# Expert tiles of a mixture layer as one stream across the borders of token groups

## The edit

The tiles are numbered as one stream: `x_turn(n)` is `n`, and the transposes, first layers, GELUs and loads of rows run ahead of the second layers without regard to the groups. Only the first tile of all is opened apart. A row load whose place, eight tiles ahead, would come in a step up to that of its group's scatter is put off to the start of the step after the scatter (`load_deferred`); for the second group that is no tile, for the third tiles 78 to 80, for the fourth tiles 117 to 122.

```diff
         def x_turn(n):
-            return n // TILES * (TILES + 2) + n % TILES
+            return n
+
+        def loaded_late(m):
+            g = m // TILES
+            scatter_step = -1 if g == 0 else g * GROUP - 2
+            if m < XT:
+                return 0
+            return scatter_step + 1 if tile_step[m - XT] <= scatter_step else None
...
         # SyncE
-            def open_group(k, at):
-                for n in step_tiles.get(k, [])[at:at + 1]:
-                    if n % TILES == 0:
-                        for m in range(XT):
-                            load_rows(n + m)
+            def load_deferred(k):
+                for m in range(NTILES):
+                    if loaded_late(m) == k:
+                        load_rows(m)
 
             def tile_rows(k, at):
                 for n in step_tiles.get(k, [])[at:at + 1]:
-                    s = n % TILES
                     store_tile(n)
-                    if s + XT < TILES:
+                    if n + XT < NTILES and loaded_late(n + XT) is None:
                         load_rows(n + XT)
-                open_group(k, at + 1)
...
                 for b in combined_at.get(k - 1, []):
                     if b // GROUP < NG - 1:
                         store(b)
-                open_group(k, 0)
+                load_deferred(k)
...
         # TensorE
             def first_layers(k, at):
                 for n in step_tiles.get(k, [])[at:at + 1]:
-                    if n % TILES + 1 < TILES:
+                    if n + 1 < NTILES:
                         tile_up(n + 1)
 
             def second_layers(k, at):
                 for n in step_tiles.get(k, [])[at:at + 1]:
-                    if n % TILES + 2 < TILES:
+                    if n + 2 < NTILES:
                         tile_turn(n + 2, x_turned)
                     tile_down(n)
-                open_group(k, at + 1)
...
         # ScalarE
             def hidden(k, at):
                 for n in step_tiles.get(k, [])[at:at + 1]:
-                    if n % TILES + 1 < TILES:
+                    if n + 1 < NTILES:
                         gelu(n + 1)
 
             def turned_rows(k, at):
                 for n in step_tiles.get(k, [])[at:at + 1]:
-                    copy_turn(y_turn(n), slice(0 if n % TILES + 2 < TILES else 1, 2))
-                open_group(k, at + 1)
+                    copy_turn(y_turn(n), slice(0 if n + 2 < NTILES else 1, 2))
```

More of the change, by code:

```diff
@@ L685, in tile_down, with open_tiles @@
                 nc.tensor.matmul(ps_f[:, 1, :], ones_parts[:], b2, start=False, stop=True).then_inc(turn_psum.sem, 1)
-            def open_group(k, at):
-                for n in step_tiles.get(k, [])[at:at + 1]:
-                    if n % TILES == 0:
+            def open_tiles(k):
+                for n in step_tiles.get(k, [])[0:1]:
+                    if n == 0:
                         tile_turn(n, turn_psum)
@@ L846, in _ @@
                 o, n, j, far, routed = k - 1, k + 1, ln_block(k), k + 2, routed_group(k)
-                open_group(k, 0)
+                open_tiles(k)
                 if k == -1:
@@ L1089, in copy_turn @@
                 if e >= FS:
[L1090 to L1094, removed]
+                    n = e - FS
+                    act.wait_ge(hidden_psum.sem, hidden_psum.value(n))
+                    if n >= 2:
+                        act.wait_ge(y_stored.of(n - 2), y_stored.value(n - 2))
                 act.activation(turned[:, e % FS, parts, :], ps_f[:, parts, :], ACT.Copy).then_inc(turn_copied.sem, 1)
```

## The computation

```
xn = layernorm(x)
out = x + attention(xn) + experts(xn)

attention: per token, 8 heads of 16 channels become complex states of q and k,
           three entangling steps mix neighbouring heads; per token an 8 x 8 pattern
           of heads gives 4 softmaxes, which weigh the values; then a projection
experts:   scores = xn @ Wg; the top 2 of 8 experts, softmax of their two scores
           y = sum over the two of gate * (gelu(xn @ W1[e] + b1[e]) @ W2[e] + b2[e])
```

## Baseline

| what | value |
|---|---|
| time, median of 3 runs | 1137.66 us (1126.71 to 1140.32) |
| profiled execution: its own time | 1139.05 us |
| its span in the trace | 1137.3 us |
| TensorE busy with matmuls | 812.4 us (71%) |
| VectorE busy | 732.3 us (64%) |
| ScalarE busy | 734.9 us (65%) |
| GpSimd busy | 466.6 us (41%) |
| mean granted clock of TensorE | 0.87 of full speed |
| chain that ended last, by engine | ScalarE 21%, TensorE 19%, VectorE 15%, issue 12%, GpSimd 11%, DMA 11%, queue of SyncE 7% |

### Profiler output for the unedited kernel

The page is one execution under the profiler, slowest core; times in us unless marked ns, Lnnn a source line. Parts: engine busy times, 40 slices in busy tenths (PEclk is TensorE's granted clock), DMA queues, the critical chain, the costliest instruction groups (busy, mean ns, idle before and its releaser), DMA issues.

```text
span 1137.3 us, 28208 instructions
## 1 busy us (share of the span) xinstructions
PE 812.4 (71%) x10145; PEld 680.0 (60%) x10145; DVE 732.3 (64%) x1310; ACT 734.9 (65%) x1554; POOL 466.6 (41%) x429
## 2 busy tenths in 40 slices
PE   3433189697876778788786888778786887887743
PEld 2221177676665666667675677667675675766641
DVE  5665067587857277577766767677765777675625
ACT  3434078686866577775776867776766786877520
POOL 5016520304751264521674083351763274441155
PEclk9999989898988678788898987989896988898955
DMA  7415526677585647859395867749493957758674
GB/s 251 151 31 124 103 53 137 115 142 125 155 141 116 102 88 141 147 126 126 101 181 122 135 122 140 123 125 123 116 171 91 156 104 142 132 131 124 133 97 97
DMA packets 300712, 143.32 MB, mean 126 GB/s; under 512 B 151651, under 2 KB 278307, under 8 KB 300067
## 3 DMA queue, kind: packets, MB, share of 16 engines
q1 hardware_dynamic: 273699, 80.68, 44.2%
q0 software_dynamic: 12544, 31.48, 10.7%
q10 hardware_dynamic: 14336, 29.37, 9.2%
HBM read 65.28 MB, written 57.28 MB: 108 GB/s over the span
## 4 chain that ended last, share of the span: by engine, by line
ACT 21%; PE 19%; DVE 15%; issue 12%; POOL 11%; DMA 11%; SPq 7%; ACTq 2%; DVEq 1%; POOLq 0%
PE ps_h L668 6%; DVE xy L1506 6%; POOL got L1327 4%; ACT hid L1102 4%; PE ps_f L683 4%; DMA k_rows<-states 3%; PE ps_a L758 2%; DVE xy L1686 2%; POOL sqx L1274 2%; POOL rows_in L1311 2%; POOL xn L1327 2%; SPq L527 2%; ACT sqx L1013 2%; ACT L1102 2%; DMA sqy<-sqx 2%
## 5 line engine op out<-in xcount | busy, mean ns | idle before, releaser
L1274 POOL TENSOR_TENSOR sqx<-sqx,sqy 128x512 f32<-128x512 f32 x64 | 98.0, 1557 | 463.3 <-ACT sqy L1014 365.4
L668 PE MATMUL ps_h<-turned,w_up 128*128 128x128 f32 x1248 | 208.0, 318 | 87.2 <-ACT turned L1095 70.5
L668 PEld LDWEIGHTS ps_h<-turned,w_up 128*128 128x128 f32 x1248 | 180.6, 222 | 122.8 <-ACT turned L1095 92.5
L1102 ACT ACTIVATE hid<-ps_h,w_up 128x128 f32<-128x128 f32 x624 | 180.2, 379 | 80.2 <-PE ps_h L668 52.7
L683 PE MATMUL ps_f<-w_res,hid 128*128 x1248 | 191.8, 303 | 5.5 <-ACT turned L1095 3.3
L683 PEld LDWEIGHTS ps_f<-w_res,hid 128*128 128x128 f32 x1248 | 175.8, 217 | 12.8 <-issue 10.8
L1327 POOL DMA_INDIRECT got<-rows_out,row_of x104 | 118.1, 1135 | 98.7 <-DMA rows_out<-turned 64.2
L1311 POOL DMA_INDIRECT rows_in<-xn,row_of x128 | 132.7, 1036 | 38.6 <-issue 38.3
L758 PE MATMUL ps_a<-k_rows,q_rows 128*32 128x16 f32 x4096 | 101.2, 247 | 43.1 <-DMA k_rows<-states 39.3
L758 PEld LDWEIGHTS ps_a<-k_rows,q_rows 128*32 128x32 f32 x4096 | 98.5, 209 | 45.8 <-DMA k_rows<-states 40.8
L1755 DVE COPY w_up<-w_res 128x516 f32 x156 | 82.7, 547 | 55.8 <-ACT hid L1102 32.3
(11 more groups left out here) (250 smaller groups left out, 1527.1 us busy)
## 6 DMA issues: line engine op xcount, KB each, us to landing
states<-xy ACTq DMA_DIRECT2D x32, 512.0 KB
k_rows<-states SPq DMA_DIRECT2D x128, 128.0 KB
x_tile<-rows_in SPq DMA_DIRECT2D x156, 64.0 KB, 2.8
rows_out<-turned SPq DMA_DIRECT2D x156, 64.0 KB
q_rows<-states SPq DMA_DIRECT2D x128, 64.0 KB
sqy<-sqx POOLq DMA_DIRECT2D x16, 448.0 KB, 4.3
sqy<-sqx POOLq DMA_DIRECT2D x16, 384.0 KB, 3.2
rows_in<-v_rows SPq DMA_DIRECT2D x2, 2496.0 KB, 10.2
```

The lines of the kernel that those rows point to most:

```text
L668: last = nc.tensor.matmul(ps_h[:, c, :], w_up[:, n % WS, c * P:(c + 1) * P], turned[:, x_turn(n) % FS, 0, :], start=True, stop=True)
L1102: act.activation(hid[:, n % 2, c, :], ps_h[:, c, :], ACT.Gelu, bias=w_up[:, n % WS, HID + c:HID + c + 1]).then_inc(hidden_ready.sem, 1)
L1274: pool.tensor_tensor(out_, a, b, op).then_inc(sig.sem, 1)
```

## A guess before measuring

In-order queues were taken to set the time, TensorE and ScalarE standing still at group borders. 14.2 + 6.2 - 2 = 18.4 us off 1137.66 gave 1119 us, between 1107 and 1136 in 8 of 10 cases.

## On the chip

The kernel now needs 1.4% less time.

The changed kernel took 1114.19 us (median of 4 runs, 1110.55 to 1119.8) against 1136.33 us (4 runs, 1126.71 to 1140.32). The ratio of the runs is 0.9859, with a 95% interval of 0.9818 to 0.9899; on 1136.33 us that is 16.0 us less, between 11.5 and 20.7.

The account below looks back on a forecast made before the run.

Parts of the forecast that it names:

- 14.2 at the first border: First inner border between groups: TensorE's 13.23 us idle and 0.94 us of filling an empty pipe go, a gain of 14.2 us.
- 6.2 at the second: Second inner border: three loads move to the step's start; 5.27 us idle and 0.94 us go, a gain of 6.2 us.
- a loss of 2 at the third: Third inner border: the 5.70 us idle goes, about 10 us of waiting come before the pattern; net 2 us lost.
- the filling of the empty pipe: On TensorE at a border, the second transpose follows the first by 0.94 us; counted as gain at the first two borders.
- its strongest case against itself: Pattern 10 us late at third border holds up softmax and state chains; first two gaps become state and gather waits: 1147 us.
- two reasons: At the first border, groups open only after the previous last tile, and sync-queue loads issue late, taking 7.22 us to land.
- about 10: At the third border, us of waiting before the pattern, with rows of the new group landing at about 854 us.

## Looking back

### Why the prediction came out, and which of its terms did not

The kernel fell from 1136.33 to 1114.19 us, by the ratio of the runs 16.0 us (11.5 to 20.7; the two medians lie 22.1 us apart); 1119 us had been predicted, 18.4 us less, from 14.2 at the first border, 6.2 at the second and a loss of 2 at the third. The main cause of the measured gain is the one named: at the first two borders TensorE no longer stands still for rows of the new group. Its gaps of 13.23 and 5.27 us are gone. In a kernel with the first border alone opened anew, that gap is 13.22 us again and steps 3 and 4 take 139.9 us instead of 132.3; in one with the second and third opened anew, the second gap is 4.84 us and steps 7 and 8 take 129.8 us instead of 119.7. The length of a step is taken here from the start of its entangling transposes on TensorE to that of the next step's; unchanged steps differ by up to 5 us from one profile to another.

- **First border: direction right, the term of 14.2 us wrong by what it left out.** Step 3 gained 20.3 us (78.0 to 57.7), more than the 14.2 us of the gap and the filling of the empty pipe. TensorE's granted clock also rose: behind the opening it had been 0.50 for some 10 us, in the stream it was 1.00 in that place, over the step 0.88 instead of 0.80, and the step's matmuls were busy 48.62 us instead of 53.46; 14.2 and these 4.8 are 19.0 us. Then step 4 gave 12 us back (62.5 to 74.6), and 8 us are left. The prediction had no term for who meets the shortened border next. It was ScalarE, which waited 14.00 us for a gather whose start had hardly moved (375.77 to 374.51 us), since the store of the group's last tile stands behind twelve loads of states in SyncE's order. With the weighing of those rows moved later, that wait fell from 13.37 to 2.30 us and step 4 from 72.4 to 65.9, about half of what was given back; that the whole kernel gained by it is not shown (1113.31 to 1109.94 us, with overlapping intervals). With the store put ahead of the loads in the changed kernel the gather started at 363.29 us, yet the wait only halved, to 7.27, and the time was not measurably shorter (1113.34 us). What sets the rest of step 4 was not taken apart. The prediction had named gathers, in its strongest case against itself, as a place where the first two gaps might go; the first went there in part.
- **Why the first gap was there.** The prediction gave two reasons and did not part them: a group is opened only after the last tile of the one before, and SyncE issues the group's loads late. With only the store of the last tile and the eight loads of rows put ahead of the states in the kernel before, the gap fell from 13.23 to 2.56 us and the kernel took 1120.36 us against 1131.27, 9.7 us less, with no stream at all. The place in the queue was most of the gap. Opening anew kept a price of its own in that kernel, 65.2 us for step 3 against 57.7 in the stream: two stops of 2.56 and 0.46 us, and the lower clock behind them. But there step 4 gave nothing back (63.4 us), so that steps 3 and 4 took 128.6 us against the stream's 132.3, a difference that the times do not resolve: 9.7 us less (6.2 to 13.1) here, 12.0 (7.9 to 16.1) with the first border alone as a stream. The order of the queue is told by the store of the group's last tile, too: in the changed kernel it landed 9.13 us after its issue behind the twelve loads, and put ahead of them 1.52 us after it. The Trainium skill, in "DMA: Bandwidth & Descriptors", section "Queues, rings and completion order", says that on each DMA engine the descriptors of a ring are consumed in ring order. These two landings agree with it.
- **Second border: 6.2 us predicted; its step gained 7.2 and the next 4.2.** The first figure fits the idle gap and the empty pipe, as predicted: in three profiles each, with this border opened anew and streamed, the step takes 61.6 and 55.3 us on the mean. In the next step 655 matmuls were busy 56.28 us before and 51.82 after, at a granted clock of 0.83 and 0.87; the prediction had no clock in its sum. Over the same six profiles the two steps together gain about 9 us. Whether the second part belongs to the change stays open: in the kernel before with the store and the row loads at the first border put ahead, where the second border is still opened anew, that next step took 65.9 us at a clock of 0.84, against 64.9 in the changed kernel.
- **Third border: a loss of 2 us predicted, nothing measured.** The mechanism came as told: TensorE waits 10.43 us for a row of the new group ahead of the pattern, the attention matmuls of that step ("about 10" had been estimated), the old gap of 5.70 us is gone, and the step takes 61.9 us against 63.4. In three profiles each, with this border opened anew and streamed, the step takes 62.4 us on the mean either way, which fits a pattern that fills the old gap. In two further kernels with this border streamed, whose earlier steps had been shortened by moving a store or a weighing, it took 65.1 and 65.0 us, so a loss as small as the predicted one is not ruled out. At this border, where the scatter of the new group ends just ahead of it, the stream gained nothing.

The errors nearly cancelled: 6 us too much at the first border, 3 too little at the second, 2 at the third. TensorE's waits for rows went and came where the prediction had them, but its sum held no term for the 12 us given back or for the clock, so that the total came so close is partly luck.

### What to carry to other kernels

Before an order is restructured to run ahead across a border, look where the border's loads and stores stand in the issuing engine's own order: here a store and eight loads of 64 KB each, moved ahead of twelve loads of 64 and 128 KB, brought 9.7 us with no stream at all, where the whole stream brought 16.0. When a gap is taken out, follow the engine that is released to its next wait, and ask whether that wait's releaser was moved too; if it was not, part of the gap only moves along. And in a kernel with fixed orders, measure each border from mark to mark: the total hid a gain of 20 us with 12 given back. Compare several profiles before a difference of a few us in one step is believed.

### What was not expected of the hardware

TensorE's clock fell behind a short stop as behind a long one, and both cost matmul time. In the kernel before, after idling 13.23 us at the first border, it ran at a granted 0.50 from 373.0 to 382.7 us; with the row loads put ahead it idled only 2.56 us, after a stretch in which it was busy 5.08 of 8.2 us, and ran at 0.50 from 363.2 to 371.3 all the same. Eight first-layer matmuls took 1.93 to 2.07 us there and 1.16 us in the stream from 362.8 to 370.0 us, where the clock was 1.00. Over the step the matmuls were busy 53.46 us in both of these kernels and 48.62 in the stream. The Trainium skill, in "TensorE: Matmul & The Clock Gate", section "What's actually happening", tells of two levels, 1.2 and 2.4 GHz, set by how busy the engine has lately been. The rows agree: 0.50 behind the stops is the lower level, 1.00 in the stream the higher.

In the changed kernel with the store put ahead, a gather that was started 11.2 us sooner (363.29 against 374.51) landed only 6.1 us sooner (382.23 against 388.28 us), with the loads of states issued beside it: its last issue took 9.7 us to land, against 4.1 us in the later place (384.13 to 388.28). With the same store put ahead in the kernel before, the last issue took 12.6 us (372.29 to 384.86). That the loads slow the gather fits this, but no run here separates it.
